# Causal linear attention on 64-token squares: one score round, paired value products, a state for every 64 tokens

### Which function is being tuned?

```python
# B, S = 4, 1024 ; 16 heads of 8 ; phi has 16 features for each head
phi(x)  = concat(exp(u - nrm), exp(-u - nrm))        # u = x @ omega, nrm = |x|^2 / 2
scores  = where(tril, Qp @ Kp.T, 0)                  # within a chunk
num     = scores @ V + Qp @ kv_pre                   # kv_pre: sum of Kp.T @ V of all tokens before the chunk
den     = scores.sum(-1) + Qp @ ks_pre
a       = num / (den + eps)
h1      = layer_norm(out + a @ Wo + bo)
out     = layer_norm(h1 + relu(h1 @ W1 + bf1) @ W2 + bf2)
```

### What was edited?

What it does:

- Scores: each 128-token chunk is cut into four squares of 64 keys by 64 queries, and only the two causal diagonal squares are computed, for all 16 heads in one round (`SC`): 32 products of 128 columns for each task, where there were 16 of 256 and 16 of 128. The square below the diagonal is left to the state.
- Mask: two multiplies of 128 x 1024 for each task in place of four; the mask tile is one 64-column triangle.
- Values: the tile `v_by_half` has in its 128 rows one head's first 64 tokens and the other head's last 64, so that one value product sums over 128 rows and streams 64 columns.
- phi_q for the state: it is no longer an exponential of its own on ScalarE but the sum of the two parity tiles, made on GpSimd (`turn_phi_q`).
- State: one for every 64 tokens. `add_state` masks the key-value sums to their own heads and makes four sums, one after the other. State products: 32 of 64 columns in place of 16 of 128. Key-value products stream 64 columns in place of 32.
- `values`, `divide` and `attention_features` have two instructions in place of one.
- Orders: value and state products now stand in the task's own iteration, behind the key-value product; `layers` and `end` of all engines are rewritten.

```diff
-STEADY = [("AVM", 1, (4, 5)), ("HT", 2, (6,)), ("KT", 0, (7,)), ("SC0", 0, (0, 1, 2, 3)), ("XD", 3, (6,)),
-          ("W1b", 2, (5,)), ("T", 1, (4,)), ("W1a", 2, (7,)), ("VP", -1, (6,)), ("SC1", 0, (0, 1, 2, 3)), ("AT", 1, (4,)),
-          ("QP", -1, (5,)), ("KP", -1, (7,)), ("W2", 2, (6,)), ("WO", 1, (4,)), ("LQK", -1, (0, 1, 2, 3)), ("KV", 0, (7,))]
+STEADY = [("HT", 2, (6,)), ("KT", 0, (7,)), ("SC", 0, (0, 1, 2, 3)), ("XD", 3, (6,)), ("W1b", 2, (5,)),
+          ("T", 1, (4,)), ("W1a", 2, (7,)), ("VP", -1, (6,)), ("QP", -1, (5,)), ("AT", 1, (4,)), ("KP", -1, (7,)),
+          ("W2", 2, (6,)), ("WO", 1, (4,)), ("KV", 0, (7,)), ("AVM", 0, (4, 5)), ("LQK", -1, (0, 1, 2, 3))]
...
+                def scores(t):
+                    buf = t % 2
+                    logits_read(pe, t, False)
+                    logits_read(pe, t, True)
+                    claim(pe, "SC", t)
+                    for f in range(2):
+                        for s in range(CPT):
+                            at = TOK * f + CH * s
+                            for g in range(4):
+                                rg = slice(32 * g, 32 * g + 32)
+                                for h in range(2):
+                                    keys = slice(CH * s + HALF * h, CH * s + HALF * h + HALF)
+                                    ins = nc.tensor.matmul(P[HALF * h:HALF * h + HALF, g, at:at + CH], PK[rg, buf, f, keys],
+                                                           QE[rg, buf, f, 2 * s + h].rearrange("p x i -> p (x i)"),
+                                                           start=True, stop=True, skip_group_check=True)
+                                if f == 1 and s == 1 and g % 2 == 1:
+                                    ins.then_inc(scores_full, 1)
...
                         for s in range(CPT):
-                            for par in range(2):
+                            for x in range(2):
                                 for g in range(4):
-                                    to = 32 * ((g + f) % 4)
-                                    ins = nc.tensor.matmul(attn_bank(f)[to:to + 32, CH * s:CH * s + CH],
-                                                           VP[:, buf, s, 8 * f + 2 * g + par, :], SM[:, f, g, 1 - s, :, par, :],
-                                                           start=(s == 0 and par == 0), stop=False, skip_group_check=True)
+                                    at, to = CH * s + HALF * x, 32 * ((g + f) % 4)
+                                    ins = nc.tensor.matmul(attn_bank(f)[to:to + 32, at:at + HALF],
+                                                           VP[:, buf, s, 4 * f + g, 32 * x:32 * x + 32], SM[:, g, f, s, x, :],
+                                                           start=(s == 0 and x == 0), stop=False, skip_group_check=True)
...
                 def attend_state(t):
-                    for s in range(CPT):
-                        if s == 0 and opens:
-                            continue
-                        for g in range(4):
-                            rg = slice(32 * g, 32 * g + 32)
-                            for f in range(2):
-                                to = 32 * ((g + f) % 4)
-                                state = SF[rg, buf, 0, f, :] if s else SF[rg, 1 - buf, 1, f, :]
-                                ins = nc.tensor.matmul(attn_bank(f)[to:to + 32, CH * s:CH * s + CH], state,
-                                                       PQ[rg, buf, f, CH * s:CH * s + CH], start=False, stop=True,
-                                                       skip_group_check=True)
+                    buf = t % 2
+                    pe.wait_ge(turned, nth(t))
+                    pe.wait_ge(state_step, 4 * t + 4)
+                    for s in range(CPT):
+                        for x in range(2):
+                            for g in range(4):
+                                rg = slice(32 * g, 32 * g + 32)
+                                for f in range(2):
+                                    at, to = CH * s + HALF * x, 32 * ((g + f) % 4)
+                                    ins = nc.tensor.matmul(attn_bank(f)[to:to + 32, at:at + HALF],
+                                                           SF[rg, buf, s, f, 32 * x:32 * x + 32],
+                                                           PQ[rg, buf, f, s, HALF * x:HALF * x + HALF],
+                                                           start=False, stop=True, skip_group_check=True)
...
                 def layers(it):                       # TensorE
-                    if full_task(it - 1):
-                        attend_chunks(it - 1)
...
-                    if full_task(it - 1):
-                        attend_state(it - 1)
...
                     if full_task(it - 2):
                         second_product(it - 2, "W1b", (2, 3))
-                        second_product(it - 2, "W1a", (0, 1))
                     if full_task(it - 1):
                         out_projection(it - 1)
+                    if any_task(it):
+                        key_values(it)
+                    if full_task(it):
+                        attend_chunks(it)
...
                     if any_task(it + 1):
                         logits(it + 1)
...
-                    if any_task(it):
-                        key_values(it)
+                    if full_task(it - 2):
+                        second_product(it - 2, "W1a", (0, 1))
+                    if full_task(it):
+                        attend_state(it)
...
+                def mask(t, pair):
...
+                    nc.vector.tensor_tensor(SM[:, 2 * pair:2 * pair + 2].rearrange("p g f s a i -> p (g f s a) i"),
+                                            P[:, 2 * pair:2 * pair + 2, :].rearrange("p g (n i) -> p (g n) i", i=HALF),
+                                            MASK[:, :].unsqueeze(1).to_broadcast([128, 16, HALF]), ALU.mult) \
+                        .then_inc(scores_masked, 1)
...
+                def state_sum(to, start, s, h, n):
+                    nc.vector.tensor_tensor(to, start, half_slots(KVM[:, s:s + 1], h), ALU.add).then_inc(state_step, 1)
+                    dve.wait_ge(state_step, n)
...
+                def add_state(t):
+                    buf, closes = t % 2, t % NBLK == NBLK - 1
+                    full(dve, "KV", t)
...
+                    dve.wait_ge(state_step, 4 * t + 1)
+                    own = half("KV", t).rearrange("p (n a c) -> p n a c", a=2, c=SLOT)
+                    nc.vector.tensor_tensor(KVM[:, :].rearrange("p s f (x a c) -> p (s f x) a c", x=2, a=2), own,
+                                            PARM[:, :].unsqueeze(1).unsqueeze(3).to_broadcast([128, 4 * CPT, 2, SLOT]),
+                                            ALU.mult).then_inc(drained[banks_of("KV", t)[0]], 1)
+                    emptied(dve, "KV", t)
+                    attended(dve, t - 2)
+                    first, second, following = SF[:, buf, 0:1], SF[:, buf, 1:2], SF[:, 1 - buf, 0:1]
+                    state_sum(half_slots(first, 1), half_slots(first, 0), 0, 0, 4 * t + 2)
+                    state_sum(half_slots(second, 0), half_slots(first, 1), 0, 1, 4 * t + 3)
+                    state_sum(half_slots(second, 1), half_slots(second, 0), 1, 0, 4 * t + 4)
...
+                    attended(dve, t - 1)
+                    if closes:
+                        no_state(1 - buf).then_inc(state_step, 1)
                     else:
+                        state_sum(half_slots(following, 0), half_slots(second, 1), 1, 1, 4 * t + 5)
...
                 def layers(it):                       # VectorE
-                    if full_task(it - 3):
-                        feed_forward_sum(it - 3)
                     if full_task(it - 2):
-                        attention_sum(it - 2)
                         statistics_1(it - 2)
                     if any_task(it - 1):
-                        add_state(it - 1, 0)
-                        add_state(it - 1, 1)
+                        add_state(it - 1)
                     if full_task(it - 2):
                         normalise_1(it - 2)
                     if full_task(it - 3):
+                        feed_forward_sum(it - 3)
                         statistics_2(it - 3)
                     if full_task(it - 3) and feeds(it - 3):
                         normalise_2(it - 3)
                     if full_task(it):
-                        mask(it, 0, 0)
-                        mask(it, 0, 1)
+                        mask(it, 0)
                     if full_task(it - 1):
                         divide(it - 1)
                     if any_task(it + 1):
                         values(it + 1)
+                    if full_task(it):
+                        mask(it, 1)
+                    if full_task(it - 1):
+                        attention_sum(it - 1)
...
+                def turn_phi_q(t):                    # GpSimd
+                    pool.wait_ge(q_read, nth(t))
```

(107 more changed lines are left out.)

368 lines of the change are left out of this document (150 added, 218 removed).

### What did one profiled run look like?

One profiled execution on the slowest core, in us unless ns is written; L12 is line 12 of the kernel. 1 busy time (PEld: TensorE's weight loads), 2 busy tenths in 40 slices (PEclk: granted clock), 3 DMA queues, 4 the chain that ended last, 5 costly groups with the idle time before them and its releaser, 6 DMA issues.

```text
span 337.4 us, 15259 instructions; the slowest of 8 cores (333.4 to 337.4 us)
## 1 busy us (share of the span) xinstructions
PE 319.4 (95%) x6409; PEld 269.1 (80%) x6409; DVE 244.4 (72%) x565; ACT 215.7 (64%) x463; POOL 155.0 (46%) x233
## 2 busy tenths in 40 slices
PE   8978999999999999999999999999999997899993
PEld 7866888788888888888888888888878775668873
DVE  4577678678778778878678878778759557666865
ACT  2535867767876876876776876776864693535340
POOL 3511547525636624735533744543737253035432
PEclk9999999999999999999999999999999999999998
DMA  7202200110200020100120100021700000000000
GB/s 121 103 2 96 67 3 4 33 53 16 67 4 2 33 66 5 65 4 2 35 65 4 65 4 16 22 65 17 208 6 4 0 3 2 4 2 2 1 3 31
DMA packets 4631, 11.00 MB, mean 33 GB/s; under 512 B 652, under 2 KB 2004, under 8 KB 4564
## 3 DMA queue, kind: packets, MB, share of 16 engines
q1 hardware_dynamic: 4032, 9.66, 9.4%
q10 hardware_dynamic: 532, 0.37, 0.9%
HBM read 9.76 MB, written 0.26 MB: 30 GB/s over the span
## 4 chain that ended last, share of the span: by engine, by line
PE 84%; DVE 5%; issue 5%; ACT 4%; POOL 2%; POOLq 0%; DVEq 0%; ACTq 0%
PE banks L520 11%; PE banks L669 11%; PE banks L491 11%; PE banks L591 7%; PE banks L606 7%; PE banks L599 6%; PE banks L649 6%; PE banks L540 4%; PE banks L624 3%; PE banks L568 3%; PE banks L615 3%; PE banks L656 3%; PE banks L556 2%; PE banks L475 2%; PE banks L573 2%
## 5 line engine op out<-in xcount | busy, mean ns | idle before, releaser
L1382 DVE TENSOR_TENSOR scores_masked<-banks,causal 128x1024 f32<-128x1024 f32 x88 | 103.8, 1219 | 24.2 <-PE banks L491 22.4
L1782 POOL TENSOR_TENSOR ln_rstd<-ln_var_eps,minus_half 128x2 f32<-128x2 f32 x22 | 15.5, 705 | 74.7 <-DVE ln_var_eps L1402 74.3
L520 PE MATMUL banks<-scores_masked,v_padded 128*32 128x128 f32 x1408 | 45.3, 274 | 1.6 <-issue 1.2
L669 PE MATMUL banks<-w_ffn,ff_feat 128*128 128x128 f32 x352 | 43.8, 276 | 0.4 <-ACT ff_feat L1138 0.4
L491 PE MATMUL banks<-phi_q_by_parity,phi_k 32*64 32x256 f32 (+1 forms) x1408 | 42.3, 334 | 1.4 <-DVE scores_masked L1382 0.5
L1056 ACT ACTIVATE lines_squares<-banks,b_qk 128x256 f32<-128x256 f32 x92 | 36.1, 474 | 10.4 <-PE banks L573 10.4
L669 PEld LDWEIGHTS banks<-w_ffn,ff_feat 128*128 128x128 f32 x352 | 41.3, 192 | 1.2 <-issue 0.6
L520 PEld LDWEIGHTS banks<-scores_masked,v_padded 128*32 128x32 f32 x1408 | 38.2, 110 | 3.1 <-issue 3.1
L1138 ACT ACTIVATE ff_feat<-banks,tables_by_feature 128x256 f32<-128x256 f32 x88 | 36.7, 479 | 5.5 <-PE banks L656 4.0
L491 PEld LDWEIGHTS banks<-phi_q_by_parity,phi_k 32*64 32x64 f32 x1408 | 27.7, 131 | 12.6 <-issue 4.4
L1073 ACT ACTIVATE phi_q<-banks 128x512 f32<-128x512 f32 x22 | 13.2, 598 | 35.9 <-PE banks L591 35.9
(11 more groups left out here) (155 smaller groups left out, 734.2 us busy)
## 6 DMA issues: line engine op xcount, KB each, us to landing
w_ffn<-packed_w_ffn SPq DMA_DIRECT2D x6, 512.0 KB, 4.0
layer_rows<-packed_layer_rows SPq DMA_DIRECT2D x5, 512.0 KB, 3.7
w_attn<-packed_w_attn SPq DMA_DIRECT2D x5, 256.0 KB, 2.6
x_in_tok<-x SPq DMA_DIRECT2D x4, 128.0 KB, 5.9
q_int<-packed_q_int SPq DMA_DIRECT2D x1, 384.0 KB, 5.4
lora_a<-packed_lora_a SPq DMA_DIRECT2D x1, 384.0 KB, 7.6
q_bias_rows<-packed_q_bias SPq DMA_DIRECT2D x1, 384.0 KB, 9.2
layer_rows<-packed_layer_rows SPq DMA_DIRECT2D x1, 320.0 KB, 8.0
```

The source lines that it names most:

```text
L520: ins = nc.tensor.matmul(attn_bank(f)[to:to + 32, CH * s:CH * s + CH], VP[:, buf, s, 8 * f + 2 * g + par, :], SM[:, f, g, 1 - s, :, par, : ...
L669: ins = nc.tensor.matmul(chunks("W2", t)[:, s, :], Y[:, t % 2, f, CH * s:CH * s + CH], WD[:, l, f, :], start=(first and s == 0 and f == ti ...
L1382: nc.vector.tensor_tensor(SM[:, f, 2 * pair:2 * pair + 2].rearrange("p g s h a i -> p g s (h a i)"), by_chunk_, MASK[:, :, :, :, :].rearra ...
```

### How fast was the old version?

| what | value |
|---|---|
| time, median of 3 runs | 338.53 us (338.36 to 340.18) |
| span of the profiled execution, slowest of 8 cores | 337.4 us (cores 333.4 to 337.4) |
| TensorE matmul busy | 319.4 us (95%), 6409 records |
| VectorE busy | 244.4 us (72%), 565 |
| ScalarE busy | 215.7 us (64%), 463 |
| GpSimd busy | 155.0 us (46%), 233 |
| chain that ended last | TensorE 84%, VectorE 5%, issue 5%, ScalarE 4%, GpSimd 2% |
| second product of the feed-forward part (L669) | 43.8 us of TensorE, 352 records |
| granted TensorE clock | 9 of tenths or more in all slices but the last (8) |

### Faster or slower?

New time over old: 1.0206, so slower.

The changed kernel takes 346.0 us (median of 4 runs, 345.7 to 346.8) against 338.75 us of the kernel before: the ratio is 1.0206, with a 95% interval of 1.0181 to 1.0231. It is slower by 7.25 us, where 319.5 us were forecast.

The account below looks back on a forecast made before the run. The prediction took TensorE to bound the kernel: -1.08 us a task, about -24 us in 22 tasks, plus near 4 us of waiting and 1 us for the tail, gave 338.5 - 24 + 5 = 319.5 us, likely between 311 and 329.

Parts of the forecast that it names:

- 1.08 were forecast: Net saving per full task over value products, scores, state products and key-value step: -0.9 - 0.58 + 0.3 + 0.1 = -1.08 us.
- the forecast gain: Whole kernel: about -24 us of matrix time in 22 tasks, less 5 us of charges, from 338.5 to 319.5 us.
- TensorE bounds the kernel, so matrix time that goes comes off the end, as long as no new wait takes its place: Where the change acts: TensorE busy in 95% of the span, with 84% of the chain, so saved matrix time shortens the kernel.
- The value products fall from 1.79 to 0.9 us: Value products, per full task: 64 records kept, 64 columns streamed instead of 128, 1.79 us to about 0.9.
- The scores fall from 1.68 to 1.1: Scores, per full task: two rounds become one, columns fall from 6,144 to 4,096, 1.68 us to about 1.1, saving 0.58.
- The state products rise from 0.60 to 0.9: State products, per full task: double the records at half the columns, 0.60 us to about 0.9.
- The key-value step rises from 0.39 to 0.5: Key-value step, per full task: twice the columns streamed, 0.39 us to 0.5.
- Records of this form can pass at 0.39 us for 32: Rate read from the key-value step, applied to the value products: 0.39 us for 32 records, or 0.78 for 64.
- I charge 0.2 us of waiting an iteration: State product close behind the key-value step: TensorE and VectorE both need about 3 us between; waiting charged near 4 us altogether.
- The chained state sums: VectorE between key-value step and state product: three chained sums of about 250 ns, within about 3 us of work.
- this chain of sums, with the layer norm behind it: Rival: VectorE's chain keeps TensorE waiting 1.4 us in each of 22 iterations, giving 345 us; slower by over 0.5% had chance 0.04.

Follow-up runs that it names:

- the one with all three edits: Changed kernel with the GpSimd step put back, four loads spread, 16 state products of 128 columns for 32 of 64: 335.47 us, ratio 0.9885.

### Why the forecast failed

The main cause of the measured outcome is twofold, and neither part is in the products themselves, which gave 0.5 us an iteration where 1.08 were forecast. First, TensorE's instructions came late. The page of the kernel after shows them coming in blocks of 16 KB, TensorE's stops lie 256 instructions or multiples of it apart, and beside the last weight loads one stop of 4.27 us (2.4 to 4.3 us on the eight cores) with a half-rate clock behind it made a single iteration 18.65 us long where it had been 13.05: 5.6 us more, where 7.25 us were lost in all. With only these loads spread over earlier tasks the ratio to the kernel before fell from 1.0206 to 1.0093. With all weight loads at the start, both kernels stopped there and took the same time, 345.8 and 345.9 us. Second, the steady iteration did not get shorter, 12.54 us against 12.41, because a chain of VectorE steps of 7.01 us, from the output projection to the next x, took the place of the matrix work, and because late instructions lengthened every other iteration. The rewritten order had put two multiply/add steps of GpSimd (`h1_tokens`) beside VectorE's state sums. With these two put back at the end of their iteration the ratio fell to 1.0117, and iterations without a stop from 12.33 to 11.8 us; with both edits it is 0.9984, so that together the two causes account for the whole measured loss. They do not bring the forecast gain: "issue" stops of 6.7 to 10.3 us a core are still in that kernel.

Point by point:

- "TensorE bounds the kernel, so matrix time that goes comes off the end, as long as no new wait takes its place" was the step that failed. It was true of the kernel before, whose TensorE pieces followed each other without a gap, but the slack behind it was small and was not measured: in one iteration there the projection ended at 195.00 us of the span, x was normalised at 199.89, and its transposes began at 200.47, 0.6 us later. In the kernel after, VectorE's way from the projection to x takes 7.01 us, TensorE's from there to the end of the next projection 5.3 us (202.54 to 207.84 us of the span): 12.3 us an iteration, against 12.28 us of matrix work before, so that nothing was left to gain. In a run with one state product of 128 columns for two of 64 (which leaves out part of the state and takes 0.2 us less a task), the iterations without a stop stayed at 12.1 to 12.3 us and the wait for the normalised x rose from 5.0 to 8.7 us.
- "The value products fall from 1.79 to 0.9 us": they took 1.08. "The scores fall from 1.68 to 1.1": 1.14 where instructions were there, 1.5 and a stop in other iterations. "The state products rise from 0.60 to 0.9": 0.78 to 0.80. "The key-value step rises from 0.39 to 0.5": 0.58. Together -0.71 - 0.54 + 0.19 + 0.19 = -0.87 us a task for -1.08. The mechanism was right here, and the value products were the term most mis-sized.
- Left out of the sum: the second product of the feed-forward part, cut in two by the new order, takes 1.00 + 1.09 = 2.09 us for 1.78. The first product of each half has a record of 377 ns where the others have 275 and the first had 272 before: its weight load starts together with it, and the others' start 107 ns ahead. The net of all matrix work is -0.50 us (12.28 to 11.78), half of what was forecast; it is seen with the two GpSimd steps put back.
- "Records of this form can pass at 0.39 us for 32", or 12 ns each, is where the value products went wrong. The key-value step that was read streams 32 columns, the value products 64. With 64 columns the key-value step itself takes 0.58 us for 32 records, 18 ns each, and the value products 1.08 us for 64, 17 ns each.
- No term of the sum asked what supplies the records, of which the change adds 778 (6409 to 7187). A record and its weight load are two instructions, so at the state products' 0.80 us for 64 a block of 256 is used up in 1.6 us, while a fetch takes 0.9 to 1.4 us on the queue and some 1.5 us more until TensorE goes on.
- "I charge 0.2 us of waiting an iteration" for the state product behind the key-value step. There it hardly waits. The wait is further on, 0.43 us at the transposes of x. The chained state sums were taken at 250 ns from sums that read the accumulator banks; the new ones read only SBUF, and the two of four that run beside GpSimd's multiply/add steps take 0.69 and 0.78 us.
- The opposite way that the forecast named, "this chain of sums, with the layer norm behind it", at 345 us with a chance of 4%, has the right place for half of the cause. That its time is near the measured 346.0 is luck: the chain did not cost 1.4 us an iteration; it swallowed the 0.5 us that the products gave, and the rest of the loss is the stop beside the last loads.

The Trainium skill, Runtime: NRT & Kernel Launch, section "Instruction fetch mechanics", says that an engine's instructions are refilled in blocks of 16 KiB, 256 instructions, by a DMA queue of the sequencer's own, and that the cost of crossing into a new block is mostly hidden. The trace agrees on the block (58 packets of 16.4 KB, stops multiples of 256 apart); it does not on the cost, which was 4.27 us at one crossing and 0.3 to 1.4 us at others.

The Trainium skill, SBUF — State Buffer, section "SBUF: two separate sides", says that VectorE steps with two SBUF inputs and GpSimd steps that read SBUF take a shared pair of ports in turns, for a whole instruction. The trace agrees for GpSimd's multiply/add steps of 128x256: the state sums that began while one of them ran took 661 to 773 ns, and 225 ns with these steps moved away. It does not for GpSimd's step of 128x2: the sums that began while it ran took 225 ns too.

What stays open: how far the kernel would gain with VectorE's chain shortened and instructions in time at once. With the last loads spread, the two GpSimd steps put back and the state of each chunk's second half left out it reached 0.9885 of the kernel before, and still waited 0.44 us an iteration for the normalised x, whose second step took 0.77 us beside another GpSimd step in place of 0.34. Whether that step's place is all that is left there was not tried, nor which share of the gain of fewer state products comes from fewer instructions and which from the shorter step.

### What carries over to other kernels?

Before matrix time is cut from a kernel whose TensorE is full, measure how long the other engines' way through one iteration is; the gain ends there, here at 12.32 us, when the matrix work before took 12.28. Count records, not only columns: where the stream is dense in short products, keep bulk loads away from it, or spread them, and look in the chain for "issue" in the middle of a loop. When a step of GpSimd is moved, see which VectorE steps it lands beside.

### What did the runs show of the hardware?

- An "issue" stop inside a loop is a late block of instructions: the eight stops over 0.25 us between 30 and 240 us lie whole multiples of 256 entries apart, and the instruction queue has one 16.4 KB packet for about 257 entries. With DMA at 0.84 to 0.98 of its engines, TensorE stopped for 2.4 to 4.3 us, and in the old code too when its loads came early (1.7 to 4.2 us). Beside the last loads the kernel before used 399 entries in the 9.1 us between two fetches and did not stop; the kernel after had used 451 since its last fetch when it stopped.
- A stop of this kind costs twice: after 4.27 us of idleness TensorE's granted clock was at half for 3.4 us, and a transpose pair took 0.62 us for 0.37.
- VectorE's 128x64 sums of SBUF operands take 0.22 us alone or when they begin while GpSimd's 128x2 step runs, and 0.66 to 0.77 us when they begin while one of its 128x256 multiply/add steps runs. The same holds for the steps that normalise x: in the kernel after and in the one with all three edits, 60 to 230 us, the 20 that begin while GpSimd's `h_feat_lo` step runs take 0.75 to 0.80 us, all others 0.34 to 0.35. Those that read an accumulator bank are not slowed: 246 ns in the mean with GpSimd at work (20 sums) and without (28) in the kernel before, 60 to 228 us.
